# Low-rank update of a quantized weight: two rounded matmuls of 128 rows instead of one plain f32 matmul of 64 rows

## The diff under test

`q_a` and `q_b` are loaded twice, into rows 0 to 63 and into rows 64 to 127. `q_b` has no buffer of its own any more: it uses `q_out`, the tile in which a finished piece waits for its store. ScalarE rounds both (`round_ab`); VectorE subtracts the rounded value from the lower rows of A and from all of B (`split_ab`). `delta` is then A's hi over A's lo, times B's hi in both halves, plus the same times B's lo in both halves. The first adapter load moves from the start of GpSimd's program to behind the split of x. Each later rounding and split stands at step 4 of 8 (or 7 of 12) of the piece before.

```diff
@@ -115,9 +115,12 @@
         x_raw = x_staged[:, 0:2, :]
         q_room = room[:, 2 * TG:KT * TG].rearrange("p (b n) -> p b n", n=QW)
         q_w, q_scale, q_recip, q_value, q_out, q_delta, q_acc, q_acc2 = (q_room[:, i, :] for i in range(8))
+        q_b = q_out
         q_mask = sb("q_mask", [P, 6, QW], U8)
-        q_a = sb("q_a", [LRANK, P])
-        q_b = sb("q_b", [LRANK, QW])
+        q_a = sb("q_a", [2 * LRANK, P])
+        qa_stack = sb("qa_stack", [2 * LRANK, P], F32R)
+        qb_hi = sb("qb_hi", [2 * LRANK, QW], F32R)
+        qb_lo = sb("qb_lo", [2 * LRANK, QW], F32R)
 
         code = sb("code", [P, NCODE])
         small = sb("small", [P, NCODE])
@@ -154,6 +157,7 @@
         x_loaded = [sem("x_loaded0"), sem("x_loaded1")]
         b_loaded, q_loaded, q_ab_loaded = sem("b_loaded"), sem("q_loaded"), sem("q_ab_loaded")
         q_scale_loaded = sem("q_scale_loaded")
+        q_ab_rounded, q_ab_split = sem("q_ab_rounded"), sem("q_ab_split")
         x_first_loaded = [sem(f"x_first_loaded{i}") for i in range(len(FIRST_PARTS))]
         x1_loaded = sem("x1_loaded")
         exp_step = sem("exp_step")
@@ -385,12 +389,12 @@
             def load_adapter(g, i):
 
                 at, width = PIECES[i]
-                pool.dma_start(q_a[:, :], qa_in[:, bass.ds(g * 8 + at // 256, 1), :].rearrange("r a n -> r (a n)")).then_inc(q_ab_loaded, 16)
-                pool.dma_start(q_b[:, 0:width], qb_in[:, at:at + width]).then_inc(q_ab_loaded, 16)
+                for rows in (slice(0, LRANK), slice(LRANK, 2 * LRANK)):
+                    pool.dma_start(q_a[rows, :], qa_in[:, bass.ds(g * 8 + at // 256, 1), :].rearrange("r a n -> r (a n)")).then_inc(q_ab_loaded, 16)
+                    pool.dma_start(q_b[rows, 0:width], qb_in[:, at:at + width]).then_inc(q_ab_loaded, 16)
 
             pool.sem_inc(x1_free, BUFFERS)
             pool.sem_inc(piece_stored, 1)
-            load_adapter(0, 0)
             pool.dma_start(code[:, :], code_in[0:1, :].to_broadcast([P, NCODE])).then_inc(code_loaded, 16)
             pool.dma_start(e_scale, slog_in).then_inc(slog_loaded, 16)
             pool.dma_start(mask_gu[:, :], mask_gu_in).then_inc(masks_loaded, 16)
@@ -495,6 +499,7 @@
 
 
             wait(x_split, KT)
+            load_adapter(0, 0)
             load_piece(0, 0)
             load_scale(0, 0)
             with loop(pool, NG - 1) as g:
@@ -528,6 +533,11 @@
             def round_b(n, width):
                 act.wait_ge(b_loaded, n * 48 + 48)
                 copy(b_stack[:, :, 0:width], b_raw[:, :, 0:width]).then_inc(b_rounded, 1)
+
+            def round_ab(n, width):
+                act.wait_ge(q_ab_loaded, n * 64 + 64)
+                copy(qa_stack[:, :], q_a[:, :]).then_inc(q_ab_rounded, 1)
+                copy(qb_hi[:, 0:width], q_b[:, 0:width]).then_inc(q_ab_rounded, 1)
 
             def place_t(n, rows_in, sets, dst):
 
@@ -565,6 +575,7 @@
                     copy(x_hi[:, j, :], x_staged[:, j, :]).then_inc(x_rounded, 1)
             for c in range(1, SLOTS):
                 round_unit(c, 0)
+            round_ab(0, PIECES[0][1])
 
             def ffn(g, last):
                 base, half = g * U_FFN, g * (U_FFN // 2)
@@ -594,6 +605,8 @@
                             round_b(g * LN_B + q + 1, 2 * P)
                             round_act(g * FT + q, 1 + k // 2, act_hi[:, bass.ds(q, 1), :])
                         round_unit(8 + at * 8 + k, half + (i - at) * 4)
+                        if k == 4:
+                            round_ab(g * NPIECE + i + 1, PIECES[at + 1][1])
                 with loop(act, 4) as i:
                     pairs(i, 0)
                 pairs(4, 4)
@@ -622,6 +635,8 @@
                             act.wait_ge(evac_done, g * HT + j + (1 + BUFFERS))
                             copy(x_hi[:, slice(j, j + 1), :], x_raw[:, (k // 3) % 2:(k // 3) % 2 + 1, :]).then_inc(x_rounded, 1)
                         round_unit(52 + it * 12 + k, half, last)
+                        if k == 7 and not (last and it):
+                            round_ab(g * NPIECE + it + 6, PIECES[(it + 6) % NPIECE][1])
 
             def second(g, last):
                 base, half = NG * U_FFN + g * HT, NG * (U_FFN // 2) + g * (HT // 2)
@@ -682,6 +697,15 @@
                 src = x_staged[:, j:j + 1, :] if staged else x_raw[:, j % 2:j % 2 + 1, :]
                 nc.vector.tensor_tensor(x_lo[:, at, :], src, f32(x_hi[:, at, :]),
                                         ALU.subtract).then_inc(x_split, 1)
+
+            def split_ab(n, width):
+
+                under = slice(LRANK, 2 * LRANK)
+                dve.wait_ge(q_ab_rounded, n * 2 + 2)
+                nc.vector.tensor_tensor(qa_stack[under, :], q_a[under, :], f32(qa_stack[under, :]),
+                                        ALU.subtract).then_inc(q_ab_split, 1)
+                nc.vector.tensor_tensor(qb_lo[:, 0:width], q_b[:, 0:width], f32(qb_hi[:, 0:width]),
+                                        ALU.subtract).then_inc(q_ab_split, 1)
 
             def split_b(n, width):
 
@@ -878,6 +902,7 @@
 
 
             dve.wait_ge(masks_loaded, 16)
+            split_ab(0, PIECES[0][1])
 
             def ffn(g, last):
                 base = g * U_FFN
@@ -908,6 +933,8 @@
                             split_act(g * FT + q, 1 + k // 2, bass.ds(q, 1))
                         split_unit(8 + at * 8 + k, base + i * 8 + (8 + k))
                         share(steps, k, 8)
+                        if k == 4:
+                            split_ab(g * NPIECE + i + 1, PIECES[at + 1][1])
                 with loop(dve, 4) as i:
                     pairs(i, 0)
                 pairs(4, 4)
@@ -939,6 +966,8 @@
                             split_x((g + 1) * KT + j, k // 3, slice(j, j + 1))
                         split_unit(52 + it * 12 + k, base + it * 12 + (52 + k), last)
                         share(steps, k, 12)
+                        if k == 7 and not (last and it):
+                            split_ab(g * NPIECE + it + 6, PIECES[(it + 6) % NPIECE][1])
 
             def second(g, last):
                 base = NG * U_FFN + g * HT
@@ -1007,9 +1036,10 @@
 
 
                 pe.wait_ge(t_masked_s, read)
-                pe.wait_ge(q_ab_loaded, n * 32 + 32)
+                pe.wait_ge(q_ab_split, n * 2 + 2)
                 pe.wait_ge(q_step, n * QSTEPS + 1)
-                mm(t_ps[:, 0:width], q_a[:, :], q_b[:, 0:width], start=True, stop=True).then_inc(delta_done, 1)
+                mm(t_ps[:, 0:width], qa_stack[:, :], qb_hi[:, 0:width], start=True, stop=False)
+                mm(t_ps[:, 0:width], qa_stack[:, :], qb_lo[:, 0:width], start=False, stop=True).then_inc(delta_done, 1)
 
             def pair(base, c, q, k, n_b):
```

## What the kernel has to compute

```python
x = x + mlp_with_adapters(x)          # (32, 64, 1024), F = 2752, rank 16
# second layer; weight (1024, 1024), lora_A (64, 1024), lora_B (1024, 64)
lora_delta = lora_B @ lora_A * (LORA_ALPHA / LORA_RANK)      # times 0.5
cb = codebook / max(abs(codebook))
scale = exp(scale_log)                # one per row and group of 128 columns
normalized = (weight + lora_delta) / scale
idx = searchsorted((cb[:-1] + cb[1:]) * 0.5, normalized, side='left')
w = cb[idx] - normalized + normalized
w_eff = w * scale + lora_delta
x = x + x @ w_eff.T
```

## The kernel as it stood

| | |
|---|---|
| profiled execution, its own time | 1823.87 us |
| its span, first to last instruction | 1822.3 us |
| mean granted TensorE clock | 0.994 |
| TensorE matmul busy (PE) | 1784.6 us, 98% |
| VectorE busy (DVE) | 1478.2 us, 81% |
| ScalarE busy (ACT) | 621.7 us, 34% |
| GpSimd busy (POOL) | 144.5 us, 8% |
| share of the chain that ended last | TensorE 88%, VectorE 5%, ScalarE 2%, issue 2%, DMA 2% |
| from 310 to 400 us: PE, DVE, ACT busy | 90.00, 79.79, 27.63 us |
| TensorE's idle before `lora` (L1002), put down to ScalarE's `t_gu` | 11.8 us, 3 times |
| TensorE's idle before a unit (L972), put down to `x_lo`; to `w_lo` | 12.5 us, 4 times; 4.4 us, 3 times |

### Its profile

How to read it: one execution, slowest core, us unless ns; L and a number is a source line. 1 busy time by engine, 2 the same in 40 slices (tenths; PEclk the granted TensorE clock), 3 DMA queues, 4 the chain that set the end, 5 groups by cost and what they waited for, 6 DMA issues and landing times.

```text
span 1822.3 us, 28260 instructions
## 1 busy us (share of the span) xinstructions
PE 1784.6 (98%) x8400; PEld 1482.9 (81%) x8400; DVE 1478.2 (81%) x2883; ACT 621.7 (34%) x755; POOL 144.5 (8%) x268
## 2 busy tenths in 40 slices
PE   5999999999999999999999999999999999999998
PEld 4888888887888888887888888888888888888886
DVE  5888887987788887986888887987888887996553
ACT  4333334224333333224333343224333333222330
POOL 4000000010000000010000000010000000001100
PEclk8999999999999999999999999999999999999999
DMA  7555543554555544554555444555444445545552
GB/s 229 182 164 160 166 140 126 171 168 128 186 163 164 154 136 146 157 168 147 165 163 173 150 129 154 161 159 164 137 144 141 140 124 158 159 148 195 184 190 81
DMA packets 157052, 285.79 MB, mean 157 GB/s; under 512 B 16898, under 2 KB 97938, under 8 KB 156482
## 3 DMA queue, kind: packets, MB, share of 16 engines
q1 hardware_dynamic: 143906, 248.56, 43.7%
q0 software_dynamic: 13088, 36.70, 7.2%
HBM read 264.16 MB, written 44.11 MB: 169 GB/s over the span
## 4 chain that ended last, share of the span: by engine, by line
PE 88%; DVE 5%; ACT 2%; issue 2%; DMA 2%; SPq 0%; DVEq 0%; ACTq 0%; POOLq 0%; POOL 0%
PE out_ps L972 10%; PE out_ps L974 10%; PE out_ps L973 10%; PE gate_ps L972 9%; PE up_ps L972 8%; PE gate_ps L974 8%; PE gate_ps L973 8%; PE up_ps L974 8%; PE up_ps L973 8%; PE gate_ps L1002 2%; PE up_ps L1002 2%; PE t_ps L1085 2%; DVE room L774 1%; PE t_ps L1012 1%; ACT w_hi L511 1%
## 5 line engine op out<-in xcount | busy, mean ns | idle before, releaser
L511 ACT ACTIVATE w_hi<-w_raw 128x1024 fp32r<-128x1024 f32 x320 | 347.1, 1087 | 480.2 <-PE gate_ps L1002 214.3
L676 DVE TENSOR_TENSOR w_lo<-w_raw,w_hi 128x1024 fp32r<-128x1024 f32 x308 | 382.5, 1244 | 98.6 <-ACT w_hi L511 88.8
L774 DVE COPY_PREDICATED room<-q_mask,code_ps 128x256 f32<-128x256 uint8 (+1 forms) x840 | 362.6, 480 | 2.9
L972 PE MATMUL gate_ps<-x_hi,w_hi 128*128 128x512 f32 x704 | 283.9, 403 | 13.1 <-DVE x_lo L683 12.5
L974 PE MATMUL gate_ps<-x_hi,w_lo 128*128 128x512 f32 x704 | 277.8, 395 | 0.0
L973 PE MATMUL gate_ps<-x_lo,w_hi 128*128 128x512 f32 x704 | 276.4, 393 | 0.0
L768 DVE TENSOR_SCALAR q_mask<-room,thr 128x256 uint8<-128x256 f32 (+1 forms) x840 | 272.2, 365 | 0.7
L972 PE MATMUL up_ps<-x_hi,w_hi 128*128 128x512 f32 x672 | 268.3, 399 | 0.0
L972 PE MATMUL out_ps<-act_hi,w_hi 128*128 128x512 f32 x672 | 264.6, 394 | 0.2 <-DVE w_lo L676 0.2
L974 PE MATMUL up_ps<-x_hi,w_lo 128*128 128x512 f32 x672 | 262.7, 391 | 0.0
L974 PE MATMUL out_ps<-act_hi,w_lo 128*128 128x512 f32 x672 | 262.0, 390 | 0.0
(11 more groups left out here) (128 smaller groups left out, 2105.9 us busy)
## 6 DMA issues: line engine op xcount, KB each, us to landing
w_raw<-w_in SPq DMA_DIRECT2D x268, 512.0 KB, 3.5
b_raw<-bgu_gathered SPq DMA_DIRECT2D x264, 128.0 KB, 2.5
w_raw<-weff_scratch SPq DMA_DIRECT2D x32, 512.0 KB, 4.2
bgu_gathered<-bgu_in SPq DMA_DIRECT2D x32, 352.0 KB
x_scratch<-x POOLq DMA_DIRECT2D x32, 256.0 KB, 2.6
out<-x POOLq DMA_DIRECT2D x32, 256.0 KB, 2.5
ad_gathered<-ad_in SPq DMA_DIRECT2D x32, 192.0 KB
w_raw<-ad_gathered SPq DMA_DIRECT2D x12, 512.0 KB, 3.4
```

Of the source, the lines that this page charges most:

```text
L511: return nc.scalar.activation(dst, src, ACT.Copy)
L676: done = nc.vector.tensor_tensor(by_tile(w_lo, c % SLOTS), raw_by_tile(c, last), f32(by_tile(w_hi, c % SLOTS)), ALU.subtract)
L774: add(lambda: nc.vector.copy_predicated(target, q_mask[:, 2 * (i % 3) + chain, 0:width], code_of.to_broadcast([P, width])), after=0, befor ...
L972: mm(out_ap, w_hi_ap, m_hi, start=start, stop=False)
```

## Expected

The prediction took TensorE, busy for 98% of the span, to bound the kernel. From 1824.7 us it took 15 us saved and added 6.5 us of late start, giving 1816 us (stated as 1816.2, range 1811 to 1821.5).

## Measured

New time over old: 0.9964, so close to no change.

The changed kernel takes 1818.54 us (median of 9 runs, 1814.81 to 1820.58) where the kernel before takes 1824.71 us: 6.2 us less, a ratio of 0.9964 (95% interval 0.9955 to 0.9973). The profiled execution took 1815.92 us with a span of 1814.0 us, so it is one of the quicker ones.

A forecast was written before the change was run, and what follows sets the result against it.

The forecast's parts named there:

- TensorE bounds the kernel: Whole span: TensorE is busy for 98%, so its time saved in the update matmul should reach the end.
- 15 us as saved: TensorE's 28 updates: two rounded matmuls replace each plain f32 one, 11.6 us by columns, taken as 15 us with neighbours' delays.
- For the columns: Update matmuls: 20 x 0.39 us (256 columns) plus 8 x 0.48 us (384 columns) saved, 11.6 us.
- the delay around a plain matmul: TensorE around each update: matmuls beside a plain one start some 0.1 to 0.2 us late, raising 11.6 to 15 us.
- the first load is late: Start: data lands at about 38.5 us, ScalarE waits, first low-rank correction slips 6 us, plus perhaps 0.5 us for lower clock.
- VectorE's 17 us from slack: Each piece's two subtractions on VectorE: an estimated 0.6 us each, 17 us in all, absorbed by slack at 81% busy.
- The forecast's way to a slower kernel: First layer: VectorE can't absorb its 17 us, TensorE waits as much for w_lo, 1833 us; slower by over 0.2%: chance 0.07.

## Looking back

### Why the forecast of 1816 us was right in direction and size, and which of its terms were not

The change made the kernel 6.2 us faster, 1824.71 to 1818.54 us. The main cause is the matmul: two rounded matmuls in place of a plain f32 one free 16.0 us of TensorE over 28 updates, by the starts in the two traces. With everything else of the change in place and the first load early, swapping only the matmuls moved the time from 1826.18 to 1813.65 us, 12.5 us (four runs of the quicker kernel make that uncertain by over 3 us; the two traces give 13.9). Against it stands the late first load, worth 4.9 us: with that load alone put back to the start the changed kernel took 1813.65 us. This is as uncertain, and the 6.8 us by which the first update then starts earlier are the firmer number. The rest of the new work costs 1.3 us: 1826.18 us with the plain matmul kept, against 1824.84 us before. The three are steps of one way from the kernel before to the changed one, so that their sum, -6.3 us, meets the measured -6.2 is no test of them.

The forecast said that TensorE bounds the kernel and that what it saves reaches the end. That was right for most of it. TensorE streams without a wait from update to update (48.23 us apart before, 47.69 after), and a second plain update in each piece, 14.4 us of TensorE, made the kernel 13.4 us slower. But not all arrives. The 2048 tokens go through in four groups. At each of the three changes of group the next group waits for VectorE's split of its last tile of x (`x_lo`), and at two of them also for the operand `t_gu` that ScalarE places; in these places a quicker TensorE only waits longer. Between the profiles with and without the swap the three intervals with a change of group total 238.14 and 238.22 us, where TensorE's share of the saving there is 2.0 us. What else lies between 16.0 and 12.5 us is within the scatter of the runs (1812.75 to 1819.09 us for one kernel).

The forecast took 15 us as saved. TensorE's time fell by 16.0 us and 12.5 us arrived by the medians, 13.9 by the traces, so as a term of the sum it was somewhat too large, by no more than the runs can tell. It was put together from two parts, and both were off in opposite ways. For the columns it had 11.6 us; the pairs take 0.30 and 0.35 us in place of 0.63 and 0.84, which makes 20 x 0.33 + 8 x 0.49 = 10.5 us. For the delay around a plain matmul it added 3.4 us, where 16.0 - 10.5 = 5.5 us went: the distance across an update fell by 0.53 and 0.67 us. The Trainium skill, FP8 and Floating Point Precision, section TensorE Precision Notes, says that true FP32 takes four passes through the array. The trace agrees for plain matmuls in a row: the second one of 256 columns took 0.47 us, where rounded ones start 0.12 us apart.

The forecast said that the first load is late, that ScalarE stands on it, and that TensorE slips by 6.5 us. The mechanism was right. The load was queued at 33.6 us, A was rounded at 38.1 us after 12.14 us of waiting, the low-rank correction's operand `b_stack` at 41.0 us in place of 34.5, and the first update came at 58.25 us in place of 50.71. One piece was missing: behind the two roundings ScalarE loads a table for 1.28 us, which the kernel before did while it waited for weights. The slip is 7.5 us in the trace, 6.8 us against the same kernel with the early load, and 4.9 us between their medians. Of the 7.5 us some 0.7 are the clock: after the longer pause TensorE ran at the lower level (granted 0.50 from 44 to 54 us, against 0.90 before), with ten matmuls some 0.43 us apart in place of 0.23, and six such before. Lateness alone was harmless: the kernel before with its first load moved to the same place took 1825.33 against 1825.03 us, because there only the update itself waits.

The forecast took VectorE's 17 us from slack. This step failed, though it cost the forecast little. VectorE's 81% is a mean over stages. In the 50 us ahead of a change of group it waits for only 4.1 us, and the last split of x stands at the end of that queue. With VectorE's subtraction of B done three times, some 26 us more over the span, the kernel took 16.1 us longer, and TensorE's waits for `x_lo` after 60 us rose from 4.0 to 16.5 us at the same three places. The change's own 20 us came just short of that: leaving them out took `x_lo`'s waits from 7.4 to 3.3 us in the kernel with the early load and gained 1.0 us, no more than the runs scatter. The forecast's way to a slower kernel was that VectorE's work arrives whole, through the wait for `w_lo`. That didn't happen in any run; the way it does arrive is the last tile at a group's end.

That the sum came within 2.3 us is in part luck. The gain of the swap was taken 2.5 us too large and the 1.3 us of new work at nothing, while the late load was taken 1.6 us too dear, so the errors cancel in part. All three are measured to a few us only.

### What to carry to other kernels

Move work onto an engine by the idle time ahead of the tile that someone waits for, not by its mean share: 20 us were nearly free here and the next 26 cost 16. A shared buffer can force a load to a later place, and the price is set by which in-order engine waits for it and what stands behind that wait; a load that only its late consumer waits for may come late for nothing. When a matmul that sets the end is made cheaper, count the places where TensorE waits for another engine, and expect little there. Time added to TensorE is not the same test as time taken from it: the three changes of group took 1.9 us more when each update was doubled, all that was added there, and only 0.1 us less when the matmuls were swapped, where TensorE's own work fell by 2.0 us.

### What the runs showed of the hardware

A plain f32 matmul of 64 rows between rounded ones of 128 costs much more than its columns. The second of two in a row added 0.47 us (256 columns). Taking a lone one out and putting in the rounded pair, which takes 0.30 us, saved 0.53 us, so the lone one was worth 0.83 us. With 384 columns it is 0.63 us in a row against 0.67 + 0.35 = 1.02 us alone. The extra 0.36 to 0.39 us each make 20 x 0.36 + 8 x 0.39 = 10.3 of the 16.0 us: most of the gain is the mixing that is gone, not the columns. What of it falls at the way in and what at the way out the runs don't separate fully; behind a plain matmul the first rounded one was followed by the next after 0.33 us in place of 0.23. Nor do they separate the type from the 64 rows, as every plain matmul here has 64 rows and no rounded one has. Behind the rounded low-rank correction of 96 rows the next distance was 0.28 us, so a part may go with the rows.

A pause of 12.1 us at the start was followed by ten matmuls at half rate (0.43 us apart). Pauses of 6.2 and 6.7 us were followed by six such and one of 5.7 us by eight, so their number doesn't follow from the length of the pause alone. A wait on a late operand is paid a little more than once here. At the first change of group, though, the same two waits went with a granted clock of 0.96 in the kernel before and 1.00 in the changed one.
